# A graph-attention layer and its experts: edge loads of 97 rows, and the features read again from a padded copy

## The chip, the cores and the metric

The kernel runs on one core of a Trainium2 chip. Its time is the device time of one execution in microseconds (us). The profile shows one execution; its times are counted from the start of the span, the first to the last instruction.

## The reference

Node features `x` (12500 x 256), 200000 edges `src` -> `dst` with a factor each, sorted by `dst`.

```python
def gnn(feat, dist, W, w_att_src, w_att_dst, src, dst):   # 4 heads of 64
    ft = (feat @ W).reshape(n, H, OUT)
    e_src = jnp.sum(ft * w_att_src, axis=-1, keepdims=True)
    e_dst = jnp.sum(ft * w_att_dst, axis=-1, keepdims=True)
    e = e_src[src] + e_dst[dst]
    e = jnp.where(e >= 0, e, 0.2 * e)
    emax = jax.ops.segment_max(e, dst, num_segments=n)
    ex = jnp.exp(e - emax[dst])
    denom = jax.ops.segment_sum(ex, dst, num_segments=n)
    m = ft[src] * (ex / denom[dst] * dist)
    return jax.ops.segment_sum(m, dst, num_segments=n)

x = x + gnn(_layernorm(x), ...)
x = x + ffn(_layernorm(x), ...)   # a router picks 2 of 6 experts of three layers 256 x 256 for each node
```

## The kernel before

The program is a row of blocks, and between two blocks all engines meet at a barrier.

`constants` loads W and makes index rows. `edge_rows` brings the three edge arrays into SBUF as 98 partitions of 2048 elements (8 KB), turns the indices to floats, checks whether `dst` is sorted, and stores all as `edges` in DRAM. The last partition holds only a rest of 1344 elements. SP issues for each array a load of 96 rows, one of row 96 and one of the rest (L155 to L157); ahead of them goes `edge_next_i` (L151), 97 single elements. VectorE waits for all of it (semaphore `loaded`, L169) and then casts (L170, L171). `sort_edges` and `exact_bounds` are skipped with these inputs. `edge_tables` reads `edges` back (`et_rows`, L457) and makes the plan of the main stage.

`features` goes over x in 14 blocks of 7 x 128 rows, two buffers (`xin0`, `xin1`) in turn. VectorE normalizes a block (statistics L94, request of a reciprocal root L100, scaling L113), ACT makes the root at a fixed place between its copies (L121 to L123), PE turns and multiplies, ACT copies to `rowbuf`, and SP stores to `table` in DRAM (L745). SP's loop reloads `xin0` and `xin1` as soon as their norm is made (L738), and then waits for the finished rows to store them. The last block has fewer rows: VectorE clears 64 partitions of its buffer (L791) before the last 84 rows are loaded.

`main_stage` goes over the sorted edges in 196 groups of 1024. POOL gathers rows of `table` by `src` (L966), ACT and VectorE make one-hot matrices and weights, PE sums by `dst`. Whenever two blocks of nodes (a pair, 49 in all) are complete, VectorE divides, adds x (tile `m_xb`, L1053) and normalizes, and ACT's `store_light` stores `y` and the sum and loads x for the next pair. Since x ends inside the last pair, ACT has two branches there: `load_x` for all pairs but the last, `load_last_x` in two DMAs for that (L1179, L1181).

`experts` sorts the nodes by expert, gathers `y`, runs the three layers in 103 tiles and adds the result to the output.

Of the kernel before, what the change touches and what calls it, by code (L numbers as in the profile page):

```python
# [5 lines left out]
F32 = mybir.dt.float32  # L6
# [7 lines left out]
P = 128  # L14
N, D = 12500, 256
HEADS, OUT = 4, 64
E = 200000
# [4 lines left out]
NB = -(-N // P)  # L22
NBD = NB + 1
LASTROWS = N - (NB - 1) * P
NPAIR = NB // 2
# [20 lines left out]
NQ = NB // HB  # L46
ER = 98
# [78 lines left out]
def edge_rows(nc, K, src, dst, dist, edges):  # L126


    full = (ER - 1) * EW
    rest = E - full  # L130
    EVEN = ER - ER % 16
    with ExitStack() as ctx:
        raw = ctx.enter_context(nc.sbuf_tensor("edge_raw", [ER, 2, EW], I32))
        rows = ctx.enter_context(nc.sbuf_tensor("edge_rows", [ER, 3, EW], F32))
        falls = ctx.enter_context(nc.sbuf_tensor("edge_falls", [ER, EW], F32))
        next_i = ctx.enter_context(nc.sbuf_tensor("edge_next_i", [ER, 1], I32))
        nxt = ctx.enter_context(nc.sbuf_tensor("edge_next", [ER, 1], F32))
        some = ctx.enter_context(nc.sbuf_tensor("edge_some", [ER, 2], F32))
        ones = ctx.enter_context(nc.sbuf_tensor("edge_ones", [ER, 1], F32))
        ps = ctx.enter_context(nc.psum_tensor("edge_ps", [P, 512], F32))  # L140
        names = ("padded", "loaded", "made", "stored", "next_in", "steps", "compared", "counted")
        padded, loaded, made, stored, next_in, steps, compared, counted = [
            ctx.enter_context(nc.semaphore("er_" + n)) for n in names]
        block = ctx.enter_context(nc.Block("edge_rows"))

        @block.sync
        def _(sp):
            sp.wait_ge(padded, 4)

            with nc.allow_non_contiguous_dma(reason="one element a row"):  # L150
                sp.dma_start(next_i[0:ER - 1, :], dst[EW:E].rearrange("(p n) -> p n", n=1)[0::EW, :])\  # L151
                  .then_inc(next_in, 16)
            d = dist.rearrange("n a b -> (n a b)")
            for to, a in ((raw[:, 0, :], src), (raw[:, 1, :], dst), (rows[:, 2, :], d)):
                sp.dma_start(to[0:EVEN, :], a[0:EVEN * EW].rearrange("(p n) -> p n", n=EW)).then_inc(loaded, 16)  # L155
                sp.dma_start(to[EVEN:ER - 1, :], a[EVEN * EW:full].rearrange("(p n) -> p n", n=EW)).then_inc(loaded, 16)
                sp.dma_start(to[ER - 1:ER, 0:rest], a[full:E].rearrange("(p n) -> p n", n=rest)).then_inc(loaded, 16)  # L157
            sp.wait_ge(made, 2)
            sp.wait_ge(loaded, 144)
            sp.dma_start(edges.rearrange("a (p n) -> p a n", n=EW), rows[:, :, :]).then_inc(stored, 16)  # L160
            sp.wait_ge(stored, 16)

        @block.vector
        def _(dve):
            nc.vector.memset(raw[:, 0, :], 0).then_inc(padded, 1)
            nc.vector.memset(raw[:, 1, :], int(PAD_DST)).then_inc(padded, 1)
            nc.vector.memset(rows[:, 2, :], 0.0).then_inc(padded, 1)
            nc.vector.memset(next_i[:, :], int(PAD_DST)).then_inc(padded, 1)
            dve.wait_ge(loaded, 144)  # L169
            nc.vector.tensor_copy(rows[:, 0, :], raw[:, 0, :]).then_inc(made, 1)  # L170
            nc.vector.tensor_copy(rows[:, 1, :], raw[:, 1, :]).then_inc(made, 1)  # L171

            st, v = Steps(dve, steps), nc.vector
            dve.wait_ge(next_in, 16)
            dve.wait_ge(made, 2)
            st.did(v.tensor_copy(nxt[:, :], next_i[:, :]))
            st.did(v.memset(ones[:, :], 1.0))
            st.did(v.tensor_tensor(falls[:, 0:EW - 1], rows[:, 1, 0:EW - 1], rows[:, 1, 1:EW], ALU.is_gt))
            st.settle()
            st.did(v.tensor_reduce(some[:, 0:1], falls[:, 0:EW - 1], AX.X, ALU.max))  # L180
            st.did(v.tensor_tensor(some[:, 1:2], rows[:, 1, EW - 1:EW], nxt[:, :], ALU.is_gt))
            st.settle()
            v.nop().then_inc(compared, 1)
            dve.wait_ge(counted, 1)
            st.did(v.tensor_reduce(nxt[0:1, :], ps[0:1, 0:2], AX.X, ALU.max))
            st.settle()
            st.did(v.tensor_scalar(K.unsorted[:, :], nxt[0:1, :], 0.5, None, ALU.is_gt))
            st.settle()

        @block.tensor  # L190
        def _(pe):
            pe.wait_ge(compared, 1)
            nc.tensor.matmul(ps[0:1, 0:2], ones[:, :], some[:, :], start=True, stop=True).then_inc(counted, 1)
# [511 lines left out]
                                               AX.X, ALU.add))  # L705


def features(nc, x, K, table):

    with ExitStack() as ctx:
# [11 lines left out]
        padded, steps, asked, given, between, normed, turned, copied, multiplied, row_made, scored = [  # L724
            ctx.enter_context(nc.semaphore("f_" + n)) for n in names]
        loaded = [ctx.enter_context(nc.semaphore(f"f_loaded{h}")) for h in range(2)]
        stored = [ctx.enter_context(nc.semaphore(f"f_stored{h}")) for h in range(2)]
        block = ctx.enter_context(nc.Block("features"))
        LAST = NQ // 2 - 1
# [5 lines left out]
        @block.sync  # L735
        def _(sp):
            def load(q, h):
                sp.dma_start(xin[h][:, :, :], rows_of(x, q)).then_inc(loaded[h], 16)  # L738

            def freed(h, it):  # L740
                sp.wait_ge(normed, 2 * it + h + 1)

            def store(q, h, it):
                sp.wait_ge(row_made, (2 * it + h + 1) * HB)
                sp.dma_start(rows_of(table, q), rowbuf[h][:, :, :]).then_inc(stored[h], 16)  # L745

            def iteration(it, more):
                freed(0, it)
                load(2 * it + 2, 0)
                freed(1, it)  # L750
                if more:
                    load(2 * it + 3, 1)
                else:

                    sp.dma_start(xin[1][:, 0:HB - 1, :], rows_of(x, NQ - 1, HB - 1)).then_inc(loaded[1], 16)
                    sp.wait_ge(padded, 1)
                    sp.dma_start(xin[1][0:LASTROWS, HB - 1, :], x[(NB - 1) * P:N, :]).then_inc(loaded[1], 16)
                store(2 * it, 0, it)
                store(2 * it + 1, 1, it)

            load(0, 0)
            load(1, 1)
            with sp.Fori(0, LAST - 1) as it:
                iteration(it, True)
            iteration(LAST - 1, False)
            store(2 * LAST, 0, LAST)
            store(2 * LAST + 1, 1, LAST)
            for h in range(2):
                sp.wait_ge(stored[h], 16 * (LAST + 1))

        @block.vector
        def _(dve):
# [14 lines left out]
                norm(2 * it, 0, it)  # L787
                norm(2 * it + 1, 1, it)
            norm(2 * LAST, 0, LAST)
            dve.wait_ge(normed, 2 * LAST)  # L790
            nc.vector.memset(xin[1][64:P, HB - 1, :], 0.0).then_inc(padded, 1)  # L791
            norm(2 * LAST + 1, 1, LAST, extra=16)

# [65 lines left out]
                multiply(2 * it + 1, 1)  # L859


def main_stage(nc, K, table, x, sched, ydram, w, out):


    rw1, rb1, rw2, rb2 = w[0:4]
    with ExitStack() as ctx:
# [112 lines left out]
        def _(dve):  # L979
# [56 lines left out]
            def take_sums(pair, adds):  # L1036
# [9 lines left out]
                for i in range(2):  # L1046
# [1 line left out]
                        x1[:, i, :].rearrange("p (h n) -> p h n", h=HEADS),  # L1048
                        both[:, i, 0:D].rearrange("p (h n) -> p h n", h=HEADS),
                        den[:, i, :].unsqueeze(2).broadcast_to([P, HEADS, OUT]), ALU.mult))  # L1050
                dve.wait_ge(x_in, 16 * (pair + 1 + pair // (NPAIR - 1)))
                st.settle()
                st.did(v.tensor_tensor(x1[:, :, :], x1[:, :, :], xb[:, :, :], ALU.add))  # L1053
                st.did(v.tensor_copy(both, none[:, :].unsqueeze(2).broadcast_to([P, 2, ROW])))
# [79 lines left out]
        def _(act):  # L1134
# [5 lines left out]
                act.load(words[q], plan[0:1, bass.ds(k * 2 + NODE_AT, 2)])  # L1140

            def load_x(pair):
                act.dma_start(xb[:, :, :], x[bass.ds(pair * (2 * P), 2 * P), :]
                              .rearrange("(i p) n -> p i n", p=P)).then_inc(x_in, 16)

            def load_last_x():
                act.dma_start(xb[:, 0, :], x[(NB - 2) * P:(NB - 1) * P, :]).then_inc(x_in, 16)
                act.dma_start(xb[0:LASTROWS, 1, :], x[(NB - 1) * P:N, :]).then_inc(x_in, 16)

            def onehot(k, i):  # L1150

# [18 lines left out]
            def store_light(pair):  # L1170
# [5 lines left out]
                with act.If(pair < NPAIR - 1):  # L1176
                    act.dma_start(out[bass.ds((pair % (NPAIR - 1)) * (2 * P), 2 * P), :].rearrange("(i p) n -> p i n", p=P),
                                  x1[:, :, :]).then_inc(x1_stored, 16)
                with act.If(pair < NPAIR - 2):  # L1179
                    load_x((pair + 1) % (NPAIR - 1))  # L1180
                with act.If(pair == NPAIR - 2):  # L1181
                    load_last_x()

            def copy_turned(pair):
                act.wait_ge(y_turned, pair + 2)
# [628 lines left out]
def gnn_ffn_kernel(nc, x, src, dst, dist, W, att_src, att_dst, *rest):  # L1814
# [2 lines left out]
    edges = nc.dram_tensor("edges", [3, EP], F32).ap()  # L1817
    sched = nc.dram_tensor("sched", [1, PLAN], I32).ap()
    table = nc.dram_tensor("table", [NB * P, ROW], F32).ap()
    ydram = nc.dram_tensor("ydram", [NB * P, YW], F32).ap()  # L1820
    sorted_edges = nc.dram_tensor("sorted_edges", [EP, 4], F32).ap()
    K.edges = edges
    with ExitStack() as ctx:
# [8 lines left out]
        with ExitStack() as early:  # L1832
# [5 lines left out]
            edge_rows(nc, K, src, dst, dist, edges)  # L1838
            sort_edges(nc, K, edges, sorted_edges)
            edge_tables(nc, edges, K, sched)  # L1840
            features(nc, x, K, table)
            lookup_table(nc, K)
        exact_bounds(nc, K, table, sched)
        main_stage(nc, K, table, x, sched, ydram, w, out)
        experts(nc, K, ydram, w, out)


# [20 lines left out]
```

## Time and profile before

| | |
|---|---|
| median of 3 runs | 3367.69 us (3364.84 to 3367.78) |
| time of the profiled execution | 3364.84 us |
| its span | 3363.1 us |
| busy share PE / DVE / ACT / POOL | 72% / 59% / 46% / 62% |
| mean granted clock of TensorE | 0.854 |
| DMA over the span | 444.54 MB, mean 132 GB/s |

A busy share is the time in which an engine executed, over the span. "DMA share" in a row is the mean busy share of 16 DMA engines, and PEclk the clock granted to TensorE (1.00 is full speed). Traffic views cut their window into 40 equal slices; a packet is one contiguous piece that a DMA engine moves, and the last number of their second line counts the small ones. In rows of waits stand the waiting engine and line, what ended the wait, the total in us, how often, and the longest. SPq and ACTq are instructions of these engines' queues that issue DMAs or decide branches.

### The profile page before, as it was taken

What the parts mean: (1) busy time and instruction counts of PE and PEld (TensorE: products, weight loads), DVE (VectorE), ACT (ScalarE), POOL (GpSimd) and SP (SyncE); (2) the same over time, 40 slices, a digit from 0 to 9 for tenths busy, and PEclk for the clock granted to TensorE, in tenths of its full rate; (3) what the DMA queues carried; (4) which work ended last, traced back from release to release, by engine and by line L of the source; (5) the groups of instructions that cost most, each with busy time, mean ns of one, the idle gap of its engine ahead of it and who ended that gap; (6) DMA issues with size and microseconds to landing.
All of it is one profiled execution on the core that took longest, in us unless ns stands there. A gap on an engine that the chain in (4) does not pass through costs nothing. (4 is left out here: it accounts for less than half of the span.)

```text
span 3363.1 us, 59945 instructions
## 1 busy us (share of the span) xinstructions
PE 2412.4 (72%) x15542; PEld 1930.9 (57%) x15543; DVE 2001.0 (59%) x4402; ACT 1558.5 (46%) x3023; POOL 2099.3 (62%) x2064
## 2 busy tenths in 40 slices
PE   1673666666767777777777677666765998998995
PEld 1562555555555555556555555555554787777774
DVE  4543454556666777777777777777777632333332
ACT  0562333333444555455555555555553554444442
POOL 0005777777777777766756665555522677777775
PEclk9996777787787888888888887888787999999998
DMA  3444555555555655555555544445425155545553
GB/s 99 137 152 139 161 157 156 169 163 164 172 168 173 175 172 173 175 167 162 160 153 154 151 145 141 140 139 145 137 62 83 41 79 79 81 79 80 79 78 48
DMA packets 231756, 444.54 MB, mean 132 GB/s; under 512 B 55832, under 2 KB 148796, under 8 KB 230783
## 3 DMA queue, kind: packets, MB, share of 16 engines
q0 software_dynamic: 114816, 262.31, 33.4%
q1 hardware_dynamic: 76924, 142.34, 14.0%
q10 hardware_dynamic: 39924, 38.86, 3.4%
q8 instruction: 34, 0.56, 0.1%
q14 instruction: 58, 0.48, 0.0%
HBM read 375.94 MB, written 68.81 MB: 132 GB/s over the span
## 5 line engine op out<-in xcount | busy, mean ns | idle before, releaser
L966 POOL DMA_INDIRECT m_rows<-table,src_col x1568 | 1510.1, 963 | 917.9 <-issue 697.0
L1298 PE MATMUL m_A<-m_msg,m_by_edge 128*128 128x260 f32 x3920 | 1222.9, 477 | 308.6 <-DVE m_msg L1023 245.0
L1298 PEld LDWEIGHTS m_A<-m_msg,m_by_edge 128*128 128x128 f32 x3920 | 923.0, 242 | 520.3 <-DVE m_msg L1023 281.0
L1023 DVE TENSOR_TENSOR m_msg<-m_rows,m_A 128x2048 f32<-128x2048 f32 x294 | 672.3, 2287 | 41.5
L1158 ACT ACTIVATE m_apart<-m_drow,nid 128x1024 bf16 x296 | 339.9, 1148 | 429.4 <-SPq L937 429.4
L1285 PE MATMUL m_E<-m_look_parts,m_by_node 128*128 x7080 | 255.1, 167 | 279.3 <-DVE m_by_edge L993 202.8
L1285 PEld LDWEIGHTS m_E<-m_look_parts,m_by_node 128*128 128x128 bf16 x7080 | 234.7, 97 | 378.3 <-issue 348.0
L993 DVE TENSOR_TENSOR m_by_edge<-row,m_E 128x512 f32<-128x512 f32 x590 | 402.0, 681 | 5.0 <-ACT m_E L1155 3.0
L1499 POOL DMA_INDIRECT out<-x_con,x_to_i x206 | 329.3, 1598 | 107.5 <-issue 78.2
L1161 ACT ACTIVATE m_by_node<-m_apart,m_one 128x1024 bf16<-128x1024 bf16 x296 | 339.9, 1148 | 9.7
L1166 ACT ACTIVATE m_z<-m_z 128x32 f32<-128x32 f32 x294 | 67.1, 228 | 584.3 <-DVE m_z L1017 472.8
L1666 DVE TENSOR_TENSOR x_con<-x_X,x_b 128x512 f32<-128x512 f32 x103 | 71.2, 692 | 394.3 <-DMA out<-x_con,x_to_i 364.8
L1020 DVE TENSOR_TENSOR m_A<-m_msg,dist_col 128x32 f32<-128x32 f32 x294 | 60.7, 206 | 347.2 <-ACT m_msg L1168 330.4
L1490 POOL DMA_INDIRECT x_yr<-ydram,x_from_i x206 | 205.4, 997 | 66.0 <-issue 62.2
L1725 ACT ACTIVATE x_h<-x_H,x_b 128x256 f32<-128x256 f32 x206 | 86.6, 471 | 300.1 <-PE x_H L1780 300.1
L1780 PE MATMUL x_H<-x_yT,x_c 128*128 128x256 f32 x824 | 201.6, 388 | 15.1 <-issue 12.0
L1791 PE MATMUL x_X<-x_c,x_h 128*128 128x256 f32 x824 | 195.3, 380 | 3.0 <-DVEq L1673 3.0
L1780 PE MATMUL x_G<-x_h,x_c 128*128 128x256 f32 x824 | 194.7, 379 | 0.0
L1715 ACT ACTIVATE x_c<-x_w 128x512 f32 x309 | 182.7, 627 | 6.1 <-DVEq L1647 5.1
L1780 PEld LDWEIGHTS x_H<-x_yT,x_c 128*128 128x128 f32 x824 | 149.2, 191 | 46.8 <-issue 30.5
L1791 PEld LDWEIGHTS x_X<-x_c,x_h 128*128 128x128 f32 x824 | 156.7, 190 | 24.7 <-issue 3.4
L1780 PEld LDWEIGHTS x_G<-x_h,x_c 128*128 128x128 f32 x824 | 156.6, 190 | 21.3
(243 smaller groups left out, 2354.5 us busy)
## 6 DMA issues: line engine op xcount, KB each, us to landing
m_drow<-edges SPq DMA_DIRECT2D x196, 512.0 KB
m_rows<-table,src_col POOLq DMA_INDIRECT x1568
ydram<-m_y ACTq DMA_DIRECT2D x49, 264.0 KB
table<-f_rowbuf SPq DMA_DIRECT2D x14, 910.0 KB, 5.4
m_xb<-in_x ACTq DMA_DIRECT2D x48, 256.0 KB
out<-m_x ACTq DMA_DIRECT2D x48, 256.0 KB
f_xin<-in_x SPq DMA_DIRECT2D x13, 896.0 KB, 6.8
x_w<-in_L_ffn_expert_w SPq DMA_DIRECT2D x18, 256.0 KB, 5.9
```

Source lines behind the costliest of these rows:

```text
L966: nc.gpsimd.indirect_dma_start(rows[:, g % RING, j, :], None, table, bass.IndirectOffsetOnAxis(ap=K.src_col[:, g, j:j + 1], axis=0)).then_ ...
L993: v.tensor_tensor(by_edge[i % 3][:, s, :], K.row[:, :].unsqueeze(1).broadcast_to([P, HALF, P]), drel[i % 2][:, s].unsqueeze(2).broadcast_t ...
L1023: v.tensor_tensor(msg[q][:, :, 0:D].rearrange("p j (h n) -> p j h n", h=HEADS), rws[:, :, 0:D].rearrange("p j (h n) -> p j h n", h=HEADS), ...
L1158: a.activation(apart[i % 2][:, :], drow[:, bass.ds(g % RING, 1), :].rearrange("p a n -> p (a n)"), ACT.Abs, bias=K.nid[:, bass.ds(b, 1)], ...
L1161: a.activation(by_node[i % 3][:, :], apart[i % 2][:, :], ACT.Relu, bias=one[:, 0:1], scale=-1.0)\
L1285: m = t.matmul(psE[i % 2][:, 8 * j:8 * j + 8], by_node[i % 3][:, j * P:(j + 1) * P], look_parts[:, bass.ds(b, 1), 8 * n:8 * n + 8].rearran ...
L1298: m = t.matmul(psA[i % 2][:, 0:ROW], by_edge[i % 3][:, j, :], msg[i % 2][:, j, :], start=(j == tiles[0]), stop=(j == tiles[-1]))
L1490: g.indirect_dma_start(yr[t % YR][:, i, :], None, ydram, bass.IndirectOffsetOnAxis(ap=from_i[:, 2 * t + i:2 * t + i + 1], axis=0))\
L1499: g.indirect_dma_start(out, bass.IndirectOffsetOnAxis(ap=to_i[:, 2 * t + i:2 * t + i + 1], axis=0), con[t % CR][:, i, :], None, bounds_che ...
L1715: a.activation(into[t % 2][:, :, :].rearrange("p c n -> p (c n)"), of[:, bass.ds(expert(t), 1), :, :].rearrange("p e c n -> p (e c n)"), A ...
L1780: i = t_.matmul(ps[t % 2][:, m * TILE:(m + 1) * TILE], weight[t % 2][:, c, m * P:(m + 1) * P], of[t % 2][:, c, :], start=(c == 0), stop=(c ...
L1791: m = t_.matmul(psX[t % 2][:, i * D:(i + 1) * D], h2[t % 2][:, c, i * P:(i + 1) * P], c3[t % 2][:, c, :], start=(c == 0), stop=(c == 1))
```

## The change

Three parts. In `edge_rows` each array is loaded by one DMA of 97 rows and one of the rest. In `features` SP stores each loaded block of x to a new DRAM tensor `xpad` (98 x 128 rows, the cleared ones included), and a buffer is reloaded only when that store has landed. In `main_stage` all pairs, the last too, load x from `xpad` with one DMA and no branch; behind the last pair one more load is issued, of the first pair's rows, and waited for at the end.

```diff
@@ edge_rows
             d = dist.rearrange("n a b -> (n a b)")
-            for to, a in ((raw[:, 0, :], src), (raw[:, 1, :], dst), (rows[:, 2, :], d)):
-                sp.dma_start(to[0:EVEN, :], a[0:EVEN * EW].rearrange("(p n) -> p n", n=EW)).then_inc(loaded, 16)
-                sp.dma_start(to[EVEN:ER - 1, :], a[EVEN * EW:full].rearrange("(p n) -> p n", n=EW)).then_inc(loaded, 16)
-                sp.dma_start(to[ER - 1:ER, 0:rest], a[full:E].rearrange("(p n) -> p n", n=rest)).then_inc(loaded, 16)
+            for i, a in enumerate((src, dst)):
+                sp.dma_start(raw[0:ER - 1, i, :],
+                             a[0:full].rearrange("(p n) -> p n", n=EW)).then_inc(loaded, 16)
+                sp.dma_start(raw[ER - 1:ER, i, 0:rest],
+                             a[full:E].rearrange("(p n) -> p n", n=rest)).then_inc(loaded, 16)
+            sp.dma_start(rows[0:ER - 1, 2, :],
+                         d[0:full].rearrange("(p n) -> p n", n=EW)).then_inc(loaded, 16)
+            sp.dma_start(rows[ER - 1:ER, 2, 0:rest],
+                         d[full:E].rearrange("(p n) -> p n", n=rest)).then_inc(loaded, 16)
             sp.wait_ge(made, 2)
-            sp.wait_ge(loaded, 144)
+            sp.wait_ge(loaded, 96)
@@ features, SP
+            def keep(q, h, it):
+                sp.wait_ge(loaded[h], 16 * (it + 1))
+                sp.dma_start(rows_of(xpad, q), xin[h][:, :, :]).then_inc(kept[h], 16)
+
             def freed(h, it):
+                sp.wait_ge(kept[h], 16 * (it + 1))
                 sp.wait_ge(normed, 2 * it + h + 1)
             def iteration(it, more):
+                keep(2 * it, 0, it)
+                keep(2 * it + 1, 1, it)
                 freed(0, it)
                 load(2 * it + 2, 0)
                 freed(1, it)
             iteration(LAST - 1, False)
+            keep(2 * LAST, 0, LAST)
+            sp.wait_ge(loaded[1], 16 * (LAST + 2))
+            sp.dma_start(rows_of(xpad, NQ - 1), xin[1][:, :, :]).then_inc(kept[1], 16)
             store(2 * LAST, 0, LAST)
             store(2 * LAST + 1, 1, LAST)
@@ features, VectorE
-            dve.wait_ge(normed, 2 * LAST)
+            dve.wait_ge(kept[1], 16 * LAST)
             nc.vector.memset(xin[1][64:P, HB - 1, :], 0.0).then_inc(padded, 1)
@@ main_stage, ACT
             def load_x(pair):
-                act.dma_start(xb[:, :, :], x[bass.ds(pair * (2 * P), 2 * P), :]
+                act.dma_start(xb[:, :, :], xpad[bass.ds(pair * (2 * P), 2 * P), :]
                               .rearrange("(i p) n -> p i n", p=P)).then_inc(x_in, 16)
-            def load_last_x():
-                act.dma_start(xb[:, 0, :], x[(NB - 2) * P:(NB - 1) * P, :]).then_inc(x_in, 16)
-                act.dma_start(xb[0:LASTROWS, 1, :], x[(NB - 1) * P:N, :]).then_inc(x_in, 16)
-                with act.If(pair < NPAIR - 2):
-                    load_x((pair + 1) % (NPAIR - 1))
-                with act.If(pair == NPAIR - 2):
-                    load_last_x()
+                load_x((pair + 1) % NPAIR)
```

SP's queue in `edge_rows`, before (`edge_raw` and `edge_rows` are the tiles of the indices and of the floats; a shape is partitions x elements; what an instruction waits for stands in brackets):

```order
L151 DMA edge_next_i<-in_dst 97x1 [waits er_padded]
L155 DMA edge_raw<-in_src 96x2048
L156 DMA edge_raw<-in_src 1x2048
L157 DMA edge_raw<-in_src 1x1344
L155 DMA edge_raw<-in_dst 96x2048
L156 DMA edge_raw<-in_dst 1x2048
L157 DMA edge_raw<-in_dst 1x1344
L155 DMA edge_rows<-in_edge_attr_1x 96x2048
L156 DMA edge_rows<-in_edge_attr_1x 1x2048
L157 DMA edge_rows<-in_edge_attr_1x 1x1344
L160 DMA edges<-edge_rows 98x3x2048 [waits er_loaded,er_made]
```

And the same place of the changed kernel:

```order
L150 DMA edge_next_i<-in_dst 97x1 [waits er_padded]
L153 DMA edge_raw<-in_src 97x2048
L155 DMA edge_raw<-in_src 1x1344
L153 DMA edge_raw<-in_dst 97x2048
L155 DMA edge_raw<-in_dst 1x1344
L158 DMA edge_rows<-in_edge_attr_1x 97x2048
L160 DMA edge_rows<-in_edge_attr_1x 1x1344
L164 DMA edges<-edge_rows 98x3x2048 [waits er_loaded,er_made]
```

The three DMAs of a single row are gone, and the three large ones have 97 rows for 96.

SP's loop in `features`, before:

```order
L738 ISA [waits f_normed]
L738 DMA f_xin<-in_x 128x7x256
L738 ISA [waits f_normed]
L738 DMA f_xin<-in_x 128x7x256
L744 REGISTER_ALU
L745 ISA [waits f_row_made]
L745 DMA table<-f_rowbuf 128x7x260
```

And of the changed kernel:

```order
L747 ISA [waits f_loaded0]
L747 DMA xpad<-f_xin 128x7x256
L747 ISA [waits f_loaded1]
L747 DMA xpad<-f_xin 128x7x256
L743 ISA [waits f_normed,f_kept0]
L743 DMA f_xin<-in_x 128x7x256
L743 ISA [waits f_normed,f_kept1]
L743 DMA f_xin<-in_x 128x7x256
L754 REGISTER_ALU
L755 ISA [waits f_row_made]
L755 DMA table<-f_rowbuf 128x7x260
```

Two stores, each behind a wait for its buffer's load, have come ahead of the two reloads, and these have one wait more each.

## Rows read from the trace of the kernel before

**Rows 1.** Windows: span, busy us (count) by engine, then PEclk, DMA share, GB/s.

```profile
8.70:42.90 34.20, 0.19 (x2) 0.09 (x2) 12.67 (x13) 0.00 (x0) 0.00 (x0) 1.00 0.49 141
...
80.60:270.00 189.40, 127.95 (x591) 100.07 (x591) 90.42 (x392) 111.23 (x350) 0.00 (x0) 0.93 0.44 137
270.00:2543.00 2273.00, 1574.82 (x11590) 1247.44 (x11590) 1561.98 (x3197) 1067.11 (x1819) 1510.06 (x1568) 0.81 0.53 154
```

**Rows 2.** Timeline of the edge block: start us, us, engine, line, what.

```profile
14.84 0.30 SPq L151 DMA_DIRECT2D edge_next_i<-in_dst  x1
15.19 0.45 SPq L155 DMA_DIRECT2D edge_raw<-in_src  x1
...
28.74 1.23 DVE L170 CAST edge_rows<-edge_raw 98x2048 f32<-98x2048 int32 x1 [13.94 <-DMA edge_rows<-in_edge_attr_1x]
...
31.12 0.35 SPq L160 DMA_DIRECT2D edges<-edge_rows  x1
```

**Rows 3.** DMA traffic of 14 to 31 us; the GB/s row has 40 slices.

```profile
GB/s 0 0 0 0 0 193 96 251 386 270 289 193 308 251 109 193 289 270 251 212 231 270 212 212 225 231 251 212 154 19 19 19 19 13 0 0 0 0 0 0
DMA packets 446, 2.40 MB, mean 141 GB/s; under 512 B 152, under 2 KB 152, under 8 KB 155
...
q1 hardware_dynamic: 446, 2.40, 60.0%
```

**Rows 4.** DMA traffic of 43 to 55 us, the load of `et_rows`.

```profile
q1 hardware_dynamic: 308, 2.41, 66.6%
```

**Rows 5.** DMA traffic of 27 to 28.6 us, the end of the edge loads.

```profile
GB/s 0 0 0 0 0 0 0 0 0 0 205 0 0 0 0 0 0 0 205 0 0 0 0 0 0 0 134 0 0 0 0 0 0 0 0 0 0 0 0 0
...
q1 hardware_dynamic: 6, 0.02, 3.3%
```

**Rows 6.** DMA traffic of 87.5 to 89 us, end of the first x loads.

```profile
GB/s 55 82 109 109 82 82 55 55 55 27 0 27 27 27 27 27 27 0 27 27 27 27 27 27 0 27 27 27 27 27 27 27 0 27 27 27 27 27 27 0
```

**Rows 7.** Timeline of one turn of the loop in `features`.

```profile
143.50 0.40 SPq L745 DMA_DIRECT2D table<-f_rowbuf  x1
...
144.46 9.44 SPq L738 DMA_DIRECT2D f_xin<-in_x  x2
...
153.78 2.38 DVE L94 BATCH_NORM_STATS2 f_stats<-f_xin 128x6 f32<-128x256 f32 x7 [0.51 <-DVE f_xn L113]
...
156.81 0.17 DVE L100 TENSOR_SCALAR f_v<-f_mv 128x7 f32<-128x7 f32 x1
...
159.54 1.28 ACT L121 ACT_TABLE_LOAD   x1
...
167.95 0.40 SPq L738 DMA_DIRECT2D f_xin<-in_x  x1
```

**Rows 8.** SP's waits; landing of L738, of L745; traffic of 143 to 153 us.

```profile
SPq L738 <- DVEq L780: 59.5, 6, 13.8
...
DMA to landing us min/median/max: 5.1/6.8/7.4
...
DMA to landing us min/median/max: 4.3/5.4/8.2
...
GB/s 0 0 0 0 0 62 337 358 358 345 362 333 241 324 204 204 191 195 220 292 344 299 307 356 344 381 385 393 356 139 25 25 16 0 0 0 0 0 0 0
DMA packets 1824, 1.85 MB, mean 185 GB/s; under 512 B 32, under 2 KB 1824, under 8 KB 1824
```

**Rows 9.** ACT's branches at L1179 and L1181; waits of 1800 to 2200 us.

```profile
L1179 ACTq COMPARE_BRANCH  x49: 42/42/57, 641.3 to 2535.2; - x49
...
L1181 ACTq COMPARE_BRANCH  x49: 34/50/50, 642.0 to 2535.4; - x49
...
ACT m_z L1166 <- DVE m_z L1017: 119.0, 42, 6.6
```

**Rows 10.** Timeline behind the last pair, ACT's rows.

```profile
2534.59 0.43 ACTq L1174 DMA_DIRECT2D ydram<-m_y  x1
2536.18 0.60 ACT L1186 ACTIVATE m_yT<-m_T 128x512 f32<-128x512 f32 x1 [3.19 <-PE m_T L1307]
```

More of the change, by code:

```diff
@@ L130, in edge_rows @@
     rest = E - full
-    EVEN = ER - ER % 16
     with ExitStack() as ctx:
@@ L168, in _ @@
             nc.vector.memset(next_i[:, :], int(PAD_DST)).then_inc(padded, 1)
-            dve.wait_ge(loaded, 144)
+            dve.wait_ge(loaded, 96)
             nc.vector.tensor_copy(rows[:, 0, :], raw[:, 0, :]).then_inc(made, 1)
@@ L705, in _, with features @@
                                                AX.X, ALU.add))
-def features(nc, x, K, table):
+def features(nc, x, K, table, xpad):
     with ExitStack() as ctx:
@@ L726, in features @@
         loaded = [ctx.enter_context(nc.semaphore(f"f_loaded{h}")) for h in range(2)]
+        kept = [ctx.enter_context(nc.semaphore(f"f_kept{h}")) for h in range(2)]
         stored = [ctx.enter_context(nc.semaphore(f"f_stored{h}")) for h in range(2)]
@@ L768, in _ @@
             for h in range(2):
+                sp.wait_ge(kept[h], 16 * (LAST + 1))
                 sp.wait_ge(stored[h], 16 * (LAST + 1))
@@ L859, in _, with main_stage @@
                 multiply(2 * it + 1, 1)
-def main_stage(nc, K, table, x, sched, ydram, w, out):
+def main_stage(nc, K, table, xpad, sched, ydram, w, out):
     rw1, rb1, rw2, rb2 = w[0:4]
@@ L1050, in take_sums @@
                         den[:, i, :].unsqueeze(2).broadcast_to([P, HEADS, OUT]), ALU.mult))
-                dve.wait_ge(x_in, 16 * (pair + 1 + pair // (NPAIR - 1)))
+                dve.wait_ge(x_in, 16 * (pair + 1))
                 st.settle()
@@ L1819, in gnn_ffn_kernel @@
     table = nc.dram_tensor("table", [NB * P, ROW], F32).ap()
+    xpad = nc.dram_tensor("xpad", [NB * P, D], F32).ap()
     ydram = nc.dram_tensor("ydram", [NB * P, YW], F32).ap()
@@ L1840, in gnn_ffn_kernel @@
             edge_tables(nc, edges, K, sched)
-            features(nc, x, K, table)
+            features(nc, x, K, table, xpad)
             lookup_table(nc, K)
         exact_bounds(nc, K, table, sched)
-        main_stage(nc, K, table, x, sched, ydram, w, out)
+        main_stage(nc, K, table, xpad, sched, ydram, w, out)
         experts(nc, K, ydram, w, out)
```

## The prediction

> **What bounds the kernel now.** I read the busy time by stage first [rows 1]. The kernel is a series of blocks with a barrier of all engines between them, so each block's length adds directly to the total. Nothing computes in the block of 8.7 to 42.9 us except VectorE, for 12.67 of 34.2 us; the block of 80.6 to 270 us (layer norm and x·W) has PE at 128 and ACT at 111 of 189 us; the edge stage of 270 to 2543 us is shared out between POOL, VectorE and PE. Then the timeline of the first short block [rows 2]: SP issues its loads from 14.84 us on, VectorE's next instruction is the cast at 28.74 us, idle for 13.94 us on the DMA into `edge_rows`. That wait is fully exposed: no other engine has work there and the next block can't start. Last the traffic inside it [rows 3 to 6], the loop of `features` [rows 7, 8], and ACT's and the last pair's rows [rows 9, 10].
>
> **The edge loads: 97 rows in one DMA.** Before, each of the three arrays comes as 96 rows of 8 KB, one row, and a rest of 5.2 KB. After, 97 rows and the rest. Bytes and packets of 8 KB stay the same (291). (The two orders stand in the section on the change.) What changes is over how many of the 16 DMA engines they go, and that can be read from the small packets. The window holds 446 packets, 152 of them under 512 B [rows 3]. `edge_next_i` has 97 elements of 4 B; 55 are left, and they can be nothing but the marks with which each DMA engine reports its end. 3 x 16 for the 96-row loads, 3 for the single rows, 3 for the rests and 1 for `edge_next_i` make 55. So 96 rows went over 16 engines, and the 97-element DMA over one (with 16 there would be 70). The 98-row load of `et_rows` fits: 308 packets, 294 rows of 8 KB and 14 marks, so 14 engines [rows 4]. In all of them the number of engines is the largest one up to 16 that divides the rows. 97 is prime, which makes one engine for each new load.
>
> The Trainium skill says it as a rule, in "DMA: Bandwidth & Descriptors", section "Why a DMA increments its semaphore by 16 and not by 1": the largest count up to 16 that divides the slowest dimension of both sides, and its example of 127 partitions puts all on one engine; the trace agrees, by the 55 marks. Its table of specifications has about 27 GiB/s for an engine, by which 2.38 MB would take an estimated 82 us; the sum below goes by rows.
>
> Are the three loads on the same engine? The end of the old load says yes: after all others are done, packets come one after another, two of 8 KB (27.40, 27.72 us) and one of 5.2 KB (28.04 us) [rows 5]. These are the leftovers of a single row and a rest, still queued behind each other on one engine, the one that `edge_next_i` used too.
>
> How fast is that engine alone? In rows 5 the pitch is eight slices of 0.04 us, 0.32 us for 8 KB. A second place: at the end of the first x loads one engine runs alone with 1 KB packets, 25 of them in 28 slices of 0.0375 us [rows 6], 24 GB/s, or 0.34 us for 8 KB. While all 16 ran, a packet took longer: 60.0% of 16 engines over 17 us, by 294 packets, is 0.55 us [rows 3]. I take 0.32, the only row with an 8 KB packet and no neighbour. Then 291 x 0.32 = 93.1 us, and three rests of 0.21 us are 0.6. Data start at about 16.2 us [rows 3], 0.2 us go for `edge_next_i`; the end is 110.1 us instead of 28.25 (28.04 + 0.21). **+81.9 us.** Ends: 0.30 us a packet (3.3% of 16 engines over 1.6 us is 0.84 us for 2.66 packets of 8 KB, less the small ones) gives +76; 0.34 gives +88; 0.55, if the slowness is in the transfer itself and not in its neighbours, gives +149. Nothing hides any of it. Three fewer issues of 0.3 us on SP are before the data's end and give nothing.
>
> **The copy of x in `features`.** Fourteen stores of 896 KB (12.5 MB) are added, two at the top of each turn of SP's loop, and each reload of `xin` now also waits until its store has landed. In the first turn this is covered: the first loads land at about 87.4 us (80.6 and the median 6.8), their stores some 5.4 us later, and the reloads wait for VectorE anyway; that wait was 59.5 us over 6 loads [rows 8]. In the five later turns it isn't for the even buffer. Take the turn at 144.46 us [rows 7]: the load for `xin0` went out at once, since its norm was long done. Now the store of the table (issued 143.50), the two new stores, and only then the load are queued. Store and load together moved 1.85 MB in about 6.25 us (25 slices of 0.25 at more than 60 GB/s) [rows 8]; with three stores 2.7 MB, so the first new one lands at about 151.2 us, and the load goes out then, 6.8 us later than before. A load lands after 6.8 us in the median [rows 8]: 158.0 us. VectorE's statistics on it took from 153.78 to 156.81 us, 3.0 us; they would be asked at 161.0. ACT took up this request at 159.54 us, when its own work left it free [rows 7]. That is 1.5 us late, on the loop's path, since ACT, PE and VectorE are chained there block by block. Five turns: **+7.5 us.** Bounds: 0 if the store lands in 5.4 us from the queue's head (the median of the table's) [rows 8]; 5 x 4.7 = +23 if the first store ends only with the second (153.8 us) and the load takes 7.4. The last block's stores go out before the last two table stores and have landed by then: nothing. VectorE's clearing of 64 rows now waits for a store two blocks old: nothing.
>
> **ACT in the edge stage.** Two branches go at each of 49 pairs, 42 and 50 ns [rows 9] and what lies between them, about 0.2 us: 9.8 us in all on ACT. But ACT waits there for VectorE (119.0 us in 400) [rows 9]; only where VectorE waits for the exponentials behind these branches does it pay. I take **-1 us**, between -9.8 and 0. Reading x from the copy has the same bytes and rows of 1 KB. The last pair's load is one DMA instead of two: a few tenths at most. One more load goes out behind the last pair (it fetches rows that nobody uses); ACT has a gap there from 2535.0 to 2536.18 us [rows 10], and 256 KB are in before the output's last rows: 0.
>
> **Sum.** 81.9 + 7.5 - 1 = 88.4 us on the profiled execution's 3364.8 us: 3453.2. The median of the runs shown is 2.9 us above it: **3456 us.**
>
> **Rivals.** (A) One engine alone keeps 0.55 us for 8 KB. For: the packets just before the end still take that long. Against: rows 5 and 6. 3364.8 + 149 + 7.5 - 1 + 2.9 = 3523; with something between, 3480 to 3500. (B) Each load has an engine of its own, and they run beside each other: 97 x 0.32 = 31 us instead of the 12 from 16.2 to 28.25, so +19, in sum 3393. Against: the packets one by one at the end of rows 5. (C) Not slower: the 97 rows go over 14 or 16 engines with a row more on one of them, and the edge block stays as it is; the copies land before the reloads are needed, and ACT's branches pay in full: 3367.7 - 9.8 = 3358. It decides if a 97-row load is split other than by a divisor and the load in `features` lands by 156.5 us. For it: bytes are the same, and the copy's traffic is small beside 137 GB/s in the block [rows 1]. Against: the 55 marks. The page of the skill named above has an exception by which direct copies from GpSimd's queue may be dealt out over 16 engines in unequal shares; here the loads come from SP. (D) The copies cost the full 4.7 us a turn or more: 3472.
>
> **Chances.** Forecast 0.73, A (with values between) 0.15, D 0.06, B 0.03, C 0.03. What a measurement of this kernel can tell from no change is about 0.2%, 6.7 us. Faster by more than that 0.02, within it 0.02 (C, and small cases around it), slower 0.96. The range runs from 3436 (0.30 us a packet, copies hidden, a part of ACT's gain) to 3505, which leaves out most of A, B and C.
>
> **What would show it.** The cast into `edge_rows` starts at about 110 us instead of 28.7; between, DMA traffic at about 25 GB/s and a share of 0.06; 104 small packets there (97, and 7 marks). In `features` the loop's turn grows from 23.5 us (144.46 to 167.95) [rows 7] to about 25 us and ACT's request waits for VectorE; if it stays at 23.5, that term is wrong. The edge stage keeps its length within a few us. A cast before 60 us would make the forecast wrong, and one after 140 us would say A.

## The result, and the profile after

| | before | after |
|---|---|---|
| median | 3366.27 us (3363.91 to 3367.78, 4 runs) | 3444.98 us (3442.36 to 3450.21, 4 runs) |
| ratio to before | | 1.0236, 95% interval [1.0219, 1.0254] |
| profiled execution, its span | 3364.84, 3363.1 us | 3440.41, 3438.6 us |

The changed kernel is 78.7 us slower, where 88 had been forecast (3456 us, with a range of 3436 to 3505). The two profiled executions differ by 75.6 us; that of the changed kernel is not among its four runs, and is shorter than all of them. Windows of the changed kernel, by the stages of [rows 1]: window, its length, busy time (instructions) of PE, PE's weight load, DVE, ACT and POOL, then granted clock, DMA share and GB/s.

```profile
8.70:122.20 113.50, 0.19 (x2) 0.09 (x2) 12.67 (x13) 0.00 (x0) 0.00 (x0) 1.00 0.11 42
...
159.60:351.50 191.90, 128.79 (x591) 100.73 (x591) 90.44 (x392) 111.37 (x350) 0.00 (x0) 0.92 0.63 202
351.50:2623.20 2271.70, 1591.78 (x11590) 1258.88 (x11590) 1563.25 (x3197) 1067.25 (x1819) 1504.52 (x1568) 0.80 0.52 155
```

The edge block has grown from 34.2 us to 113.5 with the same 12.67 us of work in it. `features` has 191.9 for 189.4, though it moves half as much again (202 for 137 GB/s). The main stage is no longer than it was, 2271.7 us for 2273.0. So the time is lost in one place. Timeline of that block, SP's queue and VectorE:

```profile
14.92 0.31 SPq L150 DMA_DIRECT2D edge_next_i<-in_dst  x1
15.28 0.49 SPq L153 DMA_DIRECT2D edge_raw<-in_src  x1
15.82 6.67 SPq L155 DMA_DIRECT2D edge_raw<-in_src  x1
22.54 2.39 SPq L153 DMA_DIRECT2D edge_raw<-in_dst  x1
24.97 28.82 SPq L155 DMA_DIRECT2D edge_raw<-in_dst  x1
53.83 0.89 SPq L158 DMA_DIRECT2D edge_rows<-in_edge_attr_1x  x1
54.76 27.97 SPq L160 DMA_DIRECT2D edge_rows<-in_edge_attr_1x  x1
107.94 1.23 DVE L174 CAST edge_rows<-edge_raw 98x2048 f32<-98x2048 int32 x1 [93.06 <-DMA edge_rows<-in_edge_attr_1x]
```

VectorE's wait for the DMA is 93.06 us where it was 13.94 [rows 2], and the cast starts 79.2 us later (107.94 less 28.74). The traffic of 14 to 108.5 us:

```profile
GB/s 0 21 24 28 28 28 24 28 28 24 28 28 24 27 28 28 24 28 28 24 28 28 24 28 24 28 27 28 24 28 28 24 28 28 24 28 28 24 28 13
DMA packets 398, 2.40 MB, mean 25 GB/s; under 512 B 104, under 2 KB 104, under 8 KB 107
...
q1 hardware_dynamic: 398, 2.40, 6.1%
```

These are the bytes of [rows 3], at 25 GB/s instead of 141, with a share of 6.1%: one engine of sixteen is 6.25%. The small packets are 104, the 97 elements and 7 marks: one for each of the seven DMAs, so one engine for each. From the first data at 16.2 us to about 0.5 us ahead of the cast it is 91.3 us; less 0.8 for `edge_next_i` and the rests, over 291 packets, that is 0.31 us for 8 KB.

`features`: SP's queue in one turn of its loop, VectorE's statistics on the block loaded in it, and ACT's answer.

```profile
224.65 1.87 SPq L747 DMA_DIRECT2D xpad<-f_xin  x2
230.74 3.57 SPq L743 DMA_DIRECT2D f_xin<-in_x  x2
...
237.04 2.39 DVE L94 BATCH_NORM_STATS2 f_stats<-f_xin 128x6 f32<-128x256 f32 x7 [3.59 <-DMA f_xin<-in_x]
...
240.28 0.21 ACT L121 ACTIVATE f_r<-f_v 128x7 f32<-128x7 f32 x1 [0.88 <-DVE f_v L100]
...
249.07 1.86 SPq L747 DMA_DIRECT2D xpad<-f_xin  x2
```

The reload goes out 6.1 us into the turn, behind the copy. VectorE now waits for its data, where it had waited for its own work before [rows 7]. But ACT, which asks for the result, is held for only 0.88 us. The waits of 159 to 352 us (waiting engine and line, what ended the wait, total, times, longest), then the landing of L743 and of L747:

```profile
DVE f_stats L94 <- DMA f_xin<-in_x: 25.0, 7, 6.3
...
ACT f_r L121 <- DVE f_v L100: 10.6, 4, 8.3
...
DMA to landing us min/median/max: 5.1/6.0/6.4
...
DMA to landing us min/median/max: 4.5/6.3/9.1
```

Of ACT's 10.6 us, 8.3 are the wait at the block's start, which was there before (8.6 us); 2.3 us in three turns are new.

### The profile page after: what moved, and what is told of

Same layout as the page of the kernel before. It is cut to its first block and busy times, and to the rows that moved or that the text cites. A ratio compares the mean times of both kernels' runs of the same rounds, so it can differ in the third digit from the quotient of the medians.

```text
span 3438.6 us, 59846 instructions
## 1 busy us (share of the span) xinstructions
PE 2431.9 (71%) x15542; PEld 1943.8 (57%) x15543; DVE 2002.0 (58%) x4402; ACT 1558.5 (45%) x3023; POOL 2092.5 (61%) x2064
## 5 line engine op out<-in xcount | busy, mean ns | idle before, releaser
L1307 PE MATMUL m_A<-m_msg,m_by_edge 128*128 128x260 f32 x3920 | 1240.7, 482 | 297.8 <-DVE m_msg L1039 231.7
L1307 PEld LDWEIGHTS m_A<-m_msg,m_by_edge 128*128 128x128 f32 x3920 | 933.6, 245 | 514.6 <-DVE m_msg L1039 270.9
```

Of the source, the lines that this page charges most:

```text
L1307: m = t.matmul(psA[i % 2][:, 0:ROW], by_edge[i % 3][:, j, :], msg[i % 2][:, j, :], start=(j == tiles[0]), stop=(j == tiles[-1]))
```

## The experiments

Kernels of one group ran on one chip, beside the kernel before, whose median was 3356.29 us in the first group (9 executions), 3365.11 in the second (one) and 3364.59 in the third (29). So a time is compared within its group. The experiments start from two bases. Both are the kernel before, with the words of the plan that waits use kept at 0 or above in two ways. `base_held` passes each through a register operation; `base_u16` holds the plan in 16 bits instead of 32.

```diff
 (base_held, on ACT; the same on VectorE, SP and PE)
-                g = act.snap(words[i % 2][0], min_val=0, max_val=NG - 1)
+                act.reg_alu(group_held[i % 2], words[i % 2][0], 0, ALU.max)
+                g = act.snap(group_held[i % 2], min_val=0, max_val=NG - 1)
 (base_u16)
-    sched = nc.dram_tensor("sched", [1, PLAN], I32).ap()
+    sched = nc.dram_tensor("sched", [1, PLAN], U16).ap()
```

### The three parts of the change, apart

`base_held`:

> The kernel before, with one more register operation behind each load of a plan word that a semaphore is waited against (it holds the value at 0 or more); all kernels of this study have it, so this run is their base. One such operation takes 35 to 60 ns on a queue, once an item on ACT and on VectorE. All theories: 3366 to 3373 us; above 3380 would mean that ACT's or VectorE's queue is on the path at every item.

`e1_edges_only` adds the first part of the diff, the loads of 97 rows, and nothing else:

> The base with the edge part of the change alone: 97 rows in one DMA for each array. Theory (one DMA engine carries all three loads): +79 us over the base, the whole of the change's loss, cast at 107 to 109 us. Rival (a part of the loss comes from the copy of x or from the main stage): +65 to +74, with the rest in the run of the other parts.

`e2_copy_and_reads` adds the other two parts, `e3_copy_only` the copy in `features` alone (the main stage keeps its branches and reads `x`):

> The change with the edge part undone (96 rows, 1 row, rest): the copy of x, the waits for it and the reads from the copy. Theory: features +2.2 us, edge stage -1.2, so +1 us over the base, within 0.2%. Rival (the term of +7.5 us was right, and something in the experts hid it): +6 or more. Rival (the branches pay more than the profile of one execution shows): -4 or less.

> The base with the copy of x and its waits, while the main stage reads x itself, with both branches. Theory: +2.2 us over the base, all of it in features, whose loop has turns of 23.1 to 24.4 us. Rival (the recorded step of 1.5 us a turn): +7.5.

Five executions each; the lengths of stages are from one profiled execution of each.

| | median us | to `base_held` | ratio to before | cast at | `features` | main stage |
|---|---|---|---|---|---|---|
| before | 3356.29 | | | | | |
| `base_held` | 3377.70 | | 1.0065 [1.0051, 1.0078] | 28.23 | 187.9 | 2292.4 |
| `e1_edges_only` | 3456.69 | +79.0 | 1.03 [1.0286, 1.0314] | 107.81 | 188.9 | 2290.9 |
| `e2_copy_and_reads` | 3377.36 | -0.3 | 1.0067 [1.0053, 1.008] | 28.18 | 190.5 | 2288.5 |
| `e3_copy_only` | 3383.15 | +5.5 | 1.0078 [1.0065, 1.0092] | 28.51 | 190.5 | 2291.9 |

The edge loads cost 79.0 us, the rest together nothing that can be told: 79.0 less 0.3 is the 78.7 us of the whole change. The five executions of one kernel spread over 6 to 9 us, so that it comes out to a tenth is luck.

What the copy costs is known less well. With it `features` takes 190.5 us (191.9 in the changed kernel), without it 187.9 to 190.3 in the eleven other profiled executions, 189.1 in the mean: about +2 us. The median of `e3_copy_only` stands 5.5 us above its base, where +2.2 had been expected and +7.5 was the rival. The ranges of the two overlap (3375.7 to 3382.6, 3378.4 to 3384.2), and the profiled execution of `e3_copy_only` is its fastest. So the stage says about 2 and the medians up to 5.5; these runs do not settle which.

`base_held` itself was to be within a few us of before, and is 21 us above it (3377.70 less 3356.29). Its register operations stand on ACT and on VectorE at every item (and on SP and PE in their loops), so both engines are shown in the main stage, for `base_held` and then for `base_u16`: line, what, count, busy us, mean ns, then the idle time ahead of them with what ended it. The window is 350 to 2500 us.

```profile
L1163 ACT ACTIVATE m_E<-dst_col,m_less_base 128x8 f32 x283 | 76.5, 270 | 19.9
...
L1174 ACT ACTIVATE m_z<-m_z 128x32 f32<-128x32 f32 x284 | 64.8, 228 | 589.1 <-DVE m_z L1022 473.2 <-issue 114.0
...
L1017 DVE TENSOR_TENSOR m_z<-m_E,m_rows 128x32 f32<-128x32 f32 x283 | 53.4, 189 | 86.0 <-issue 34.9 <-DVE m_y L1084 29.6 <-PE m_E L1294 15.2
```

```profile
L1156 ACT ACTIVATE m_E<-dst_col,m_less_base 128x8 f32 x286 | 77.4, 270 | 0.0
...
L1167 ACT ACTIVATE m_z<-m_z 128x32 f32<-128x32 f32 x286 | 65.2, 228 | 590.0 <-DVE m_z L1018 478.2 <-issue 109.7
...
L1013 DVE TENSOR_TENSOR m_z<-m_E,m_rows 128x32 f32<-128x32 f32 x286 | 53.9, 189 | 70.9 <-DVE m_y L1080 27.8 <-issue 20.9 <-PE m_E L1286 12.6
```

ACT stands idle 19.9 us ahead of `m_E` in 283 items, 0.07 us each, and 0.0 without the register operation. Its long wait for VectorE ahead of `m_z` is 473 us with it and 478 without, so that wait gave back little. VectorE has more idle time too: 86.0 us ahead of its first `m_z` for 70.9. The main stages differ by 20.2 us (2292.4 and 2272.2). No run has the operation on one engine alone, so how much of the 20 us is due to which is not shown.

### How many DMA engines

`rows95` and `rows94` load 95 and 94 rows in the large DMA, and the 2 or 3 rows that are left in the small one. Five engines and two, if the rule of divisors is right.

```diff
-    EVEN = ER - ER % 16
+    EVEN = 95
```

> The base with 95 rows in the large load and 2 in the next, for each array (95 = 5 x 19). Theory (the engines of a load are the largest number up to 16 that divides its rows): 5 marks for each load of 95 and 2 for each of 2, 57 packets of 8 KB on one engine, at 0.31 us each 18 us; the wait for the loads ends at 33 to 38 us instead of 28 (93 us with 97 rows). Rival (only a prime number or 97 itself is treated so, others are spread evenly): as the base, 28 us.

> The base with 94 rows in the large load and 3 in the next (94 = 2 x 47). Theory: two engines, 141 packets of 8 KB and some each, at 0.31 us 44 us, the cast at about 60 to 62 us. If the 0.55 us of a packet beside 15 others begins with two neighbours already: 90 us or more. Rival (spread evenly): 28 us.

One execution each. Of `rows95` the traffic of 14 to 45 us and the cast:

```profile
GB/s 0 0 32 21 106 106 159 116 148 137 127 134 127 137 127 137 137 137 127 148 113 148 127 148 116 148 85 42 7 0 0 0 0 264 254 307 285 285 359 307
DMA packets 611, 4.00 MB, mean 129 GB/s; under 512 B 122, under 2 KB 122, under 8 KB 125
...
36.67 1.23 DVE L170 CAST edge_rows<-edge_raw 98x2048 f32<-98x2048 int32 x1 [21.98 <-DMA edge_rows<-in_edge_attr_1x]
```

Of `rows94` the traffic of 14 to 63 us and the cast:

```profile
DMA packets 410, 2.40 MB, mean 49 GB/s; under 512 B 116, under 2 KB 116, under 8 KB 119
...
62.60 1.23 DVE L170 CAST edge_rows<-edge_raw 98x2048 f32<-98x2048 int32 x1 [48.13 <-DMA edge_rows<-in_edge_attr_1x]
```

The marks are 122 - 97 = 25 and 116 - 97 = 19. That is 1 for `edge_next_i`, 3 for the rests, and 3 x (5 + 2) or 3 x (2 + 3) for the large and small loads: 25 and 19. So the engines are the largest divisor up to 16, for 95, 94, 3 and 2 rows too. The casts at 36.67 and 62.60 us (times 3384.39 and 3413.6, the kernel before beside them 3365.11) lie between 96 rows (28.23) and 97 (107.81), in the order of the engines and not of the rows. From 16.2 us to the cast it is 12, 20, 46 and 92 us for 16, 5, 2 and 1 engines.

The Trainium skill has this in "DMA: Bandwidth & Descriptors", section "Why a DMA increments its semaphore by 16 and not by 1": the engines are the largest number up to 16 that divides the slowest dimension of both sides. Five different counts of rows (97, 96, 95, 94, 98) agree with it here.

### Is it one engine for all three loads

`one_array_97` has the 97-row load for the distances alone; the indices keep 96 rows and one. `two_queues` is `e1_edges_only` with the loads of `dst` issued by ACT, and so in another queue.

```diff
 (two_queues)
-            for i, a in enumerate((src, dst)):
+            for i, a in ((0, src),):
+        @block.scalar
+        def _(act):
+            act.wait_ge(padded, 4)
+            act.dma_start(raw[0:ER - 1, 1, :], dst[0:full].rearrange("(p n) -> p n", n=EW)).then_inc(loaded, 16)
+            act.dma_start(raw[ER - 1:ER, 1, 0:rest], dst[full:E].rearrange("(p n) -> p n", n=rest)).then_inc(loaded, 16)
```

> The base with 97 rows in one DMA for the last of the three arrays alone. Theory: that engine has its share of the first two loads (12 packets and the leftovers, 6 us at 0.5 us) and then 97 packets at 0.31 us, 30 us: the cast at 52 to 55 us, 24 to 27 us later than in the base. Rival (the cost isn't one queue of packets, but something that all three loads share): less than 20 or more than 35 us.

> The 97-row loads as in the change, but that of dst is issued from ACT's queue and the other two from SP's. Theory (every one-engine load goes to the same engine, whatever queue issues it): the engine still carries 291 packets, and the cast stays at 107 to 109 us. Rival (each queue has an engine of its own for it): SP's engine has 194 packets, 61 us, and the cast is at about 77 us.

`one_array_97`, traffic of 14 to 60 us and the cast:

```profile
GB/s 0 57 228 321 192 190 242 135 26 28 21 28 28 28 21 28 28 21 28 28 28 21 28 28 28 21 28 28 21 28 28 28 21 28 28 5 0 0 178 285
...
55.16 1.23 DVE L171 CAST edge_rows<-edge_raw 98x2048 f32<-98x2048 int32 x1 [40.44 <-DMA edge_rows<-in_edge_attr_1x]
```

The two arrays of 96 rows are in by 23 us at 16 engines' rate; then one engine carries the third alone for 30 us. One such load costs 26.9 us (55.16 less 28.23; 3405.99 us in all), and three of them 79, nearly three times that. (The cast at 28.23 is that of `base_held`, from the first group.) They stand in a row behind each other. Even the queue makes no difference; `two_queues`, its queues' shares in the traffic of 14 to 108 us, the cast, and the same shares of 20 to 50 us alone:

```profile
q1 hardware_dynamic: 298, 1.60, 4.1%
q10 hardware_dynamic: 100, 0.80, 2.1%
...
107.67 1.23 DVE L180 CAST edge_rows<-edge_raw 98x2048 f32<-98x2048 int32 x1 [92.92 <-DMA edge_rows<-in_edge_attr_1x]
...
DMA packets 136, 0.79 MB, mean 26 GB/s; under 512 B 39, under 2 KB 39, under 8 KB 39
...
q10 hardware_dynamic: 68, 0.56, 4.4%
q1 hardware_dynamic: 68, 0.24, 2.0%
```

4.1% and 2.1% are 6.2% together, one engine's share, and the cast starts at 107.67 us (3455.41 us in all) for 107.81. Nor did one queue only wait for the other: between 20 and 50 us, when both had work, each moved 68 packets, and together they still made 26 GB/s. Both queues put a load that goes to one engine on the same one, and it served them in turn.

### What the branches cost, and a better edge block

`no_branches` is `base_u16` with the main stage's part of the change alone. It reads the first 256 columns of `table` where the kernel reads x, so x is not in its sum and its output is not that of the reference.

```diff
-                act.dma_start(xb[:, :, :], x[bass.ds(pair * (2 * P), 2 * P), :]
+                act.dma_start(xb[:, :, :], table[bass.ds(pair * (2 * P), 2 * P), 0:D]
-                with act.If(pair < NPAIR - 2):
-                    load_x((pair + 1) % (NPAIR - 1))
-                with act.If(pair == NPAIR - 2):
-                    load_last_x()
+                load_x((pair + 1) % NPAIR)
```

`early_loads` takes the edge block the other way: the loads of 96 rows stay, and go out ahead of VectorE's clearing, which now covers only what no load writes (the last 704 columns, two partitions) instead of 98 partitions of 2048.

```diff
         def _(sp):
+            d = dist.rearrange("n a b -> (n a b)")
+            for to, a in ((raw[:, 0, :], src), (raw[:, 1, :], dst), (rows[:, 2, :], d)):
+                sp.dma_start(to[0:EVEN, :], a[0:EVEN * EW].rearrange("(p n) -> p n", n=EW)).then_inc(loaded, 16)
             sp.wait_ge(padded, 4)
@@ VectorE
-            nc.vector.memset(raw[:, 0, :], 0).then_inc(padded, 1)
+            nc.vector.memset(raw[EVEN:ER, 0, rest:EW], 0).then_inc(padded, 1)
```

> The kernel before with the plan kept as 16-bit words (the table, its DRAM tensor and its copy in SBUF) in place of 32-bit ones, and no added register operations. It is a second base. Theory (the 21 us that the first base is longer come from the register operation at every item): 3356 to 3366 us, as the kernel before. Rival (a load of a 16-bit word costs more on a queue than one of 32 bits): 3370 or more.

> The second base with ACT's two branches removed and no copy of x: the next pair's rows are read from the table of x*W instead of x (so the sum lacks x and has the table's row in its place), one DMA for each of the pairs, the last too, and one more at the end. Theory (a queue operation of ACT is partly on the path of the edge stage): -1 to -4 us against the second base, all in the edge stage. Rival (the gain seen came from reading the copy): 0. Rival (all of 0.2 us a pair is on the path): -10.

> The second base, with the three loads of 96 rows issued first, ahead of any clearing, and only the unfilled end of the last two partitions cleared (704 columns in place of 2048, two partitions in place of 98). It is meant to beat both kernels. The loads' data start at about 10 us instead of 16.2, the cast comes at 21 to 22 us instead of 28.2: -6 to -7 us, 0.2%.

Eleven executions each, twelve of `no_branches`:

| | median us | ratio to before | cast at | main stage |
|---|---|---|---|---|
| before | 3364.59 | | | |
| `base_u16` | 3362.75 | 0.9999 [0.999, 1.0008] | 28.75 | 2272.2 |
| `no_branches` | 3359.58 | 0.9984 [0.9976, 0.9993] | 28.49 | 2265.5 |
| `early_loads` | 3355.76 | 0.998 [0.9972, 0.9989] | 21.92 | 2268.0 |

The 16-bit plan costs nothing, so this base is the kernel before. Without the branches it is 3.2 us faster in the medians; `e2_copy_and_reads` has 5.8 less than `e3_copy_only`. The ranges of each two overlap. So the branches are worth about 3 to 6 us, of the 9.8 that they take on ACT. The profiled main stages fit (6.7 and 3.4 us less), but can't carry it: in kernels whose main stage is the same they spread from 2268.0 to 2276.3 us without the register operations and from 2287.2 to 2292.4 with them, and the changed kernel, without branches, has 2271.7 for 2273.0.

`early_loads` is faster than both kernels of the case, by a small step: 7.0 us below its base, 8.8 below the kernel before in its group, and the cast stands 6.8 us earlier. Its edge block (timeline; SP's first issue, VectorE's clearing, and the issue behind it):

```profile
8.26 0.34 SPq L151 DMA_DIRECT2D edge_raw<-in_src  x1
8.47 0.65 DVE L167 MEMSET edge_raw<- 2x704 int32 x1 [0.49 <-PEq L662]
...
11.07 3.74 SPq L158 DMA_DIRECT2D edge_raw<-in_src  x1
...
21.92 1.23 DVE L172 CAST edge_rows<-edge_raw 98x2048 f32<-98x2048 int32 x1 [11.20 <-DMA edge_rows<-in_edge_attr_1x]
```

The first load leaves at 8.26 us, beside the clearing, where it left at 15.19 behind it [rows 2].

### Is it the length of the packets

`half_rows` (on `base_u16`) loads the 96 rows in two DMAs of 4 KB a row.

```diff
-                sp.dma_start(to[0:EVEN, :], a[0:EVEN * EW].rearrange("(p n) -> p n", n=EW)).then_inc(loaded, 16)
+                for c in range(2):
+                    cut = slice(c * GE, (c + 1) * GE)
+                    sp.dma_start(to[0:EVEN, cut], a[0:EVEN * EW].rearrange("(p n) -> p n", n=EW)[:, cut])\
+                      .then_inc(loaded, 16)
```

> The second base with each load of 96 rows in two DMAs of half rows, 4 KB a packet. Why does a packet of 8 KB take 0.55 us beside 15 others and 0.31 alone? If the long run into one partition is the reason: half the time for half the packet or less, the cast at 24 to 28 us. If a packet's cost grew with their number: 30 us or more. If the sum of all engines is limited at about 250 GB/s in this pattern: the cast stays at 28 us.

Traffic of 14 to 31 us and the cast:

```profile
GB/s 0 0 0 0 1 125 241 202 289 424 212 241 231 280 234 299 231 260 270 212 280 260 241 251 234 231 193 96 39 29 29 13 0 0 0 0 0 0 0 0
...
27.94 1.23 DVE L174 CAST edge_rows<-edge_raw 98x2048 f32<-98x2048 int32 x1 [13.29 <-DMA edge_rows<-in_edge_attr_1x]
```

The same 250 GB/s or so, and the cast at 27.94 for 28.75 us (3368.08 us in the one execution). With 16 engines at work the rate in this block is one for the bytes, whether they come in pieces of 8 or of 4 KB. Why it isn't 16 times the 27 GB/s of one engine alone isn't settled by these runs.

## Why the prediction was right, and which of its terms were not

- **The cause** was forecast as it came: 97 rows on one engine, all three loads behind each other on it, nothing that hides them. The 104 small packets, the 25 GB/s and the share of 0.06 are as forecast, and `e1_edges_only` gives the whole loss by this part alone.
- **Its size** was put at +81.9 us, and is +79.2 in the profile and +79.0 in the medians, 2.7 to 2.9 us less. The packet takes 0.31 us, not 0.32: the one pitch in [rows 5] was read in slices of 0.04 us, no finer. In the changed kernel a window of 24 to 26 us shows seven packets at a pitch of 0.30 us.
- **The copy in `features`** is a term that was mis-sized: +7.5 forecast, about +2 measured in the stage, 5.5 in the medians. The forecast took four steps. The copy's place on the path was right, and so was what follows from it, that VectorE waits for the load (25.0 us in all, and 8.6 before). But the reload went out 6.1 us into the turn, not 6.8, and it landed after 6.0, not 6.8. These 1.5 us are as much as the whole delay that had been worked out for a turn; what did come shows as 2.3 us of waits on ACT in three turns. The turns became 24.1, 24.4, 23.5 and 23.1 us, where 25 had been forecast. The step that failed was to take both times, of the first new store and of the reload, from traffic of the kernel before. There the loads had gone out beside a store of the table [rows 7, 8]; now the reload waits for its store first. That this is why it lands sooner is likely, but no run separates it.
- **ACT's branches**: -1 forecast, about 3 to 6 us regained in `no_branches` and `e2_copy_and_reads`, within the bounds of -9.8 and 0. The wait of ACT for VectorE (119.0 us in 400) [rows 9] was read as cover for most of it. `base_held` shows how little can be read from such a total: with about 475 us of such waits in 2150, operations of 0.07 us on ACT, and smaller ones on VectorE, made the stage 20 us longer.
- **The sum**: 88.4 forecast, 78.7 measured. In the medians of the experiments the three parts are 79.0, 5.5 and -5.8 us, where 81.9, 7.5 and -1 had been forecast. Each missed to the same side; by the length of `features` the copy missed by more, about 5.5 us, and then less is left for the branches. The total came close because one term is nine tenths of it.
- **The rivals.** A (0.55 us a packet for an engine alone) fell by the 0.31: the long packets before are those of sixteen engines at once. B (the loads beside each other) fell by `one_array_97` and `two_queues`. C (97 rows dealt out otherwise) fell by the marks. D (a full 4.7 us for the copies in each turn) fell by the turns.

Open is the last stage, `experts`, in which nothing was changed: 815.3 us in the changed kernel and 819.8 before. It took 813.7 to 821.1 over all profiled executions, and 815.5 in `base_held`, so it moves without the change. These 4.5 us are in the 75.6 between the two profiled executions; no run was made to find what moves it.

## What to carry to other kernels

Choose the row count of a load by its divisors and not by how few DMAs it takes: 96 + 1 rows beat 97 by 79 us here, and fewer issues gained nothing. The marks counted the engines of each DMA in these traces: small packets less those that are data. For a wait that moves, take the landing time from transfers with the same neighbours, and look at what stands between an engine's wait and the work that others need before calling a queue operation hidden.

## What the hardware showed beside this

- **SP is held while it issues.** In the changed kernel the issue of a 5.2 KB DMA took 28.82 us and another 27.97, where the same two had taken 0.29 and 0.25 us in the kernel before. Two loads of 97 rows were queued for one engine by then, and an issue seems to end only as that queue drains; how much it holds wasn't measured. In `early_loads` an issue was held for 3.74 us with 16 engines. Only the loads themselves were in SP's queue here; anything else behind them would have been late by this. The two issues in the timeline of before:

```profile
16.99 0.29 SPq L157 DMA_DIRECT2D edge_raw<-in_dst  x1
...
18.01 0.25 SPq L157 DMA_DIRECT2D edge_rows<-in_edge_attr_1x  x1
```

- **Rates by the number of engines**, 8 KB rows from DRAM to SBUF: 27 GB/s with one (20 to 100 us of the changed kernel), 54 with two (20 to 60 us of `rows94`), 133 with five (20 to 34 us of `rows95`), and only 245 with sixteen (17 to 26 us of the kernel before). The first three grow with the engines, the last doesn't. The Trainium skill's table of specifications in "DMA: Bandwidth & Descriptors" has about 27 GiB/s for an engine, which is 29 GB/s; the engine that was alone here reached 27.
- **A register operation in a loop**: 0.07 us of idle time on ACT at each of 283 items, and with VectorE's operation beside it 20 us of 3360 in all. Reading the same words from a 16-bit table costs nothing that shows (0.9999 [0.999, 1.0008]).
